# Transposed token tiles moved by 96 bytes in SBUF

**Trace summary.** The page is one execution under the profiler, slowest core; times in us unless marked ns, Lnnn a source line. Parts: engine busy times, 40 slices in busy tenths (PEclk is TensorE's granted clock), DMA queues, the critical chain, the costliest instruction groups (busy, mean ns, idle before and its releaser), DMA issues.

```text
span 439.8 us, 5447 instructions
## 1 busy us (share of the span) xinstructions
PE 420.6 (96%) x1917; PEld 298.6 (68%) x1917; DVE 271.9 (62%) x548; ACT 194.5 (44%) x285; POOL 111.2 (25%) x163
## 2 busy tenths in 40 slices
PE   6999998977999999989999999999999999999996
PEld 2587634435554555568888888887888888888884
DVE  3897755767888898669997245458752222522234
ACT  2794473553554465447885455426431111111110
POOL 3500440000000002010019413252346633333330
PEclk9999999999999999999999999999999999999999
DMA  7999999999999854226739000000000000200002
GB/s 225 411 360 242 267 287 239 265 258 262 240 195 224 288 200 159 95 97 201 257 117 190 1 25 1 0 0 1 0 0 2 0 0 1 95 1 1 1 0 95
DMA packets 60122, 58.34 MB, mean 133 GB/s; under 512 B 39488, under 2 KB 39488, under 8 KB 59072
## 3 DMA queue, kind: packets, MB, share of 16 engines
q1 hardware_dynamic: 58512, 54.86, 44.8%
q10 hardware_dynamic: 1584, 3.15, 2.6%
HBM read 55.88 MB, written 2.11 MB: 132 GB/s over the span
## 4 chain that ended last, share of the span: by engine, by line
PE 84%; DVE 6%; DMA 4%; SPq 3%; issue 2%; ACT 1%; DVEq 0%; ACTq 0%
PE bank L1263 12%; PE bank L1264 11%; PE bank L1265 11%; PE bank L1680 7%; PE bank L1678 7%; PE bank L1664 6%; PE bank L1665 6%; PE bank L1470 5%; PE bank L1456 5%; PE bank L1270 4%; PE bank L1278 4%; DMA ctx<-ctx 3%; PE bank L1439 2%; PE bank L1377 2%; SPq L344 2%
## 5 line engine op out<-in xcount | busy, mean ns | idle before, releaser
L814 ACT ACTIVATE g<-bank,b1c 128x512 f32<-128x512 f32 x32 | 22.0, 688 | 92.0 <-PE bank L1680 92.0
L1243 DVE CAST g_hi<-g 128x512 fp32r<-128x512 f32 x32 | 13.9, 434 | 74.7 <-ACT g L814 74.6
L457 POOL TENSOR_TENSOR ln_rs<-ln_ve,neg_half 128x1 f32<-128x1 f32 x24 | 14.9, 621 | 142.9 <-DVE ln_ve L843 142.5
L1678 PE MATMUL bank<-xt_lo,w1s 128*128 128x512 f32 x128 | 50.8, 397 | 0.0
L1680 PE MATMUL bank<-xt_hi,w1s 128*128 128x512 f32 x128 | 50.7, 396 | 0.0
L1664 PE MATMUL bank<-w2s,g_lo 128*128 128x512 f32 x128 | 50.4, 393 | 0.2 <-DVE g_lo L1245 0.2
L1665 PE MATMUL bank<-w2s,g_hi 128*128 128x512 f32 x128 | 50.0, 391 | 0.0
L504 POOL TENSOR_SCALAR w2s<-w2t 128x512 fp32r<-128x512 int8 x32 | 19.9, 622 | 65.8 <-PE bank L1665 65.8
L524 ACT ACTIVATE xn<-resid,ln_nb,ln_rs 128x512 f32<-128x512 f32 x24 | 19.3, 813 | 26.9 <-POOL ln_nb L459 26.9
L1456 PE MATMUL bank<-mt,qT 128*64 128x512 f32 x128 | 31.0, 605 | 0.0
L1664 PEld LDWEIGHTS bank<-w2s,g_lo 128*128 128x128 f32 x128 | 24.0, 188 | 6.1 <-issue 0.6
(11 more groups left out here) (238 smaller groups left out, 990.0 us busy)
## 6 DMA issues: line engine op xcount, KB each, us to landing
ctx<-ctx SPq DMA_DIRECT2D x10, 1024.0 KB, 12.2
ctxr<-ctx SPq DMA_DIRECT2D x32, 256.0 KB, 8.4
ctxr<-ctx SPq DMA_DIRECT2D x6, 1024.0 KB, 9.0
wab<-w1T SPq DMA_DIRECT2D x4, 1024.0 KB, 10.6
wgraw<-wgT SPq DMA_DIRECT2D x4, 1024.0 KB, 5.5
wst<-w1T SPq DMA_DIRECT2D x4, 1024.0 KB, 4.7
wst<-w2T SPq DMA_DIRECT2D x4, 1024.0 KB, 5.4
wab_late<-w2T ACTq DMA_DIRECT2D x3, 1024.0 KB, 8.8
```

The costliest lines, as they stand in the source:

```text
L814: act.activation(g32[:, n % 2, :], bank[n % 2][:, :], ACT.Gelu, bias=b1c[:, n % FC:n % FC + 1], scale=1.0).then_inc(gelu_ok, 1)
L1678: pe.matmul(bank[n % 2][:, :], w1s[:, n % 2, d, :], xt_lo[:, d, half(n // FC)], start=(d == 0), stop=False)
```

**Timings so far.**

- median of 3 runs: 443.74 us (440.0 to 444.99)
- profiled execution, its span: 439.8 us
- TensorE busy: 420.6 us (96%), 1,917 matmuls
- TensorE weight loads busy (overlap the matmuls): 298.6 us (68%)
- VectorE, ScalarE, GpSimd busy: 271.9, 194.5, 111.2 us
- chain that ended last: TensorE: 84%
- mean granted TensorE clock: 0.999

**Task.**

```python
x = x + xattn(layernorm(x), ctx, top_k=32)   # 16 x 512 context rows; q, k, v, output projection
x = x + wave(layernorm(x))   # q, k, v, gate = x @ Wqkvg.T + b; elu features,
                             # a causal convolution per head, head coupling, gate, output projection
x = x + ffn(layernorm(x))    # ternary(W1): 512 -> 2048, exact gelu, ternary(W2): 2048 -> 512
```

**Modification.** Two tiles that nothing reads or writes are declared: one of 24 words (96 bytes per partition) between `resid` and `xt_hi`, and one of 104 words (416 bytes) behind the small tiles and ahead of the first large region. `xt_hi`, `xt_lo`, the int8 weights with the raw tiles that share their place, and the small tiles (`ident`, `xn`, `mix_hi` and others) thus lie 96 bytes higher. The regions behind them lie 512 bytes higher, so that their offset modulo 512 stays as it was. Instructions, waits and transfers are the same.

```diff
         resid = sb("resid", [P, NT, D])
+        sb("edge_low", [P, 24])
         xt_hi = sb("xt_hi", [P, DC, B * T], F32R)
         xt_lo = sb("xt_lo", [P, DC, B * T], F32R)
...
         winv = sb("winv", [P, 4])
 
 
+        sb("edge_high", [P, 104])
         (ctxr,), (wgraw,), (wk_lo, wgq_lo), (conv, qfT), (wst,) = region(
```

**After the run.** The kernel now needs 1.0% less time.

The changed kernel took 438.81 us (median of 20 runs, 434.62 to 442.71) against 443.44 us before (20 runs); the ratio is 0.9899, interval 0.9869 to 0.9929. The profiled execution spans 436.4 us where the one before spanned 439.8. The ratio is of the runs within 1.5% of the fastest of their kernel, which leaves out 705.67 us before and 442.71 us after.

The account below looks back on a forecast made before the run. TensorE was taken to bound the kernel, busy 420.6 of 439.8 us. Terms of 1.3, 2.4 and 1.3 us summed to 5.0 us, cut to 4.2, giving 439.5 us with a range of 436 to 444.5.

Parts of the forecast that it names:

- The step that carried it: Trace before: wave output, both operands at one offset, 226 ns a product; key and value products 233, query features 234.5.
- the key and value products: Token tiles with key and value weights: 192 products gain 7 ns each, 1.3 us.
- query, feature and gate products: Tokens streamed: 288 products gain about 8 ns each, 2.4 us, query and gate taken at the features' pace.
- the feed-forward stage: 32 steps at up to 0.08 us, 2.6 us; half taken, 1.3 us, since the down products don't move.
- The discount: Gain cut from 5.0 to 4.2 us, as less busy neighbours may explain part of the wave output's pace.
- faster by over 1%: Whole kernel: the change makes it faster by over 1%, chance 0.46.
- within 1%: Whole kernel: the time stays within 1% of before, chance 0.45.
- The rival that was slower: Token products: weight load and stream collide at one offset, 736 products 7 ns slower, 5.2 us more, 449 us; no chance given.
- The rival that made the offset nothing: Wave output's faster pace comes wholly from less busy neighbours, the offset does nothing: 443.7 us; no chance of its own given.

**Why the prediction was right.**

**The main cause.** TensorE's pace depends on where a product's two operands lie in SBUF against each other. With the token tiles and their partners 96 bytes apart modulo 256, products of 512 columns followed each other every 233 to 235 ns; with no difference modulo 256, every 227 to 228 ns. The change took the difference away for 736 products of the token tiles, and the kernel went from 443.44 to 438.81 us. Moving the token tiles alone gave the same 438.76 us; moving the shared regions to the tokens instead gave the same 227 ns with the tokens where they had been; putting the tokens as far from the regions on the other side gave 443.46 us and 234 ns.

The features' first-to-last start and the up products' first-to-last start, worked out from the tile views of each kernel, show it side by side:

| operands apart, bytes modulo 512 | 96 query features, us | feed-forward, first to last up product, us | kernel, us |
|---|---|---|---|
| 96, tokens below (before) | 22.3 | 115.5 | 443.4 |
| 96, tokens above | 22.2 | 116.1 | 443.5 |
| 64, regions moved | 22.2 | 114.7 | 440.5 |
| 128, regions moved | 22.1 | 115.1 | 439.5 |
| 256, tokens moved | 21.5 | 113.3 | 437.7 |
| 0 (the change) | 21.6 | 113.3 | 438.8 |
| 0, tokens moved alone | 21.6 | 113.2 | 438.8 |
| 0, regions moved | 21.6 | 113.3 | 435.0 |

The three kernels with the regions moved are 2 to 4 us shorter than their products alone would make them: their attention stage is shorter, and the granted clock fell in fewer of their runs, which the last section tells.

**The step that carried it** was a comparison inside the trace before: products of the same shape in the same kernel, one kind with operands at one offset at 226 ns, the others with operands 96 bytes apart at 233 to 235. The prediction read the difference as the offset's doing, and it was. The eight products at 226 ns were a fortunate sample of the wave output, whose two operands lie in the shared regions: over 84 of its back-to-back steps the timeline gives 228.8 ns before and 228.3 after, as is right for products whose operands the change leaves at one offset, while 85 steps of the value products went from 233.5 to 227.6.

**The terms.** The prediction priced the key and value products at 1.3 us; the stretch that holds 167 of these 192 went from 45.1 us (183.8 to 228.9) to 44.1 (184.9 to 229.0), so about 1.0. It priced query, feature and gate products at 2.4 us; the query stretch gave 0.5 (23.9 to 49.6 us before, 24.1 to 49.3 after) and features and gate 1.4 (62.0 to 60.6), together 1.9. It priced the feed-forward stage at 1.3, taking half of a gap of 0.08 us a step on the ground that the down products do not move; it gave 2.2 (115.5 to 113.3). Averaged over the stage, the eight up products of a step fell from 1.870 to 1.822 us, which is 1.5 us in 32 steps, about what was priced; but the eight down products fell as well, from 1.839 to 1.817 us, 0.7 us in all, though nothing in their own pair changed. So this term was mis-sized on a reason that failed: the down products, too, were slower where they followed products whose operands were apart. In one step before, the first four of them (from 365.06 us) took 0.93 us and the next four 0.91; how it comes about is not shown. In sum the terms gave 5.1 us against 5.0 predicted, and that agreement is partly luck: the first two were 0.8 us too high and the third 0.9 too low.

**The discount** from 5.0 to 4.2, for quieter neighbours in the wave's stretch, was not called for by the paces; the medians moved 4.6 us, between the two. Much of the spread between runs goes with the granted clock, so it is worth comparing runs at a like clock. At a mean granted clock of 0.998 or more, 12 runs of the kernel before, taken beside the experiments, have a median of 440.4 us and 4 runs of the change 435.4; at 0.996, 6 runs before have 442.7 and 9 of the change 438.5. So the gain is 4 to 5 us at either clock, and the clock is not its cause. In the profiled pair the span shows only 3.4 us, mostly because the attention stage was 1.4 us longer after the change; the granted clock fell to 0.50 in it for some 3 us (see the last section). The measured 1.0% lies on the border between two bands of the forecast, faster by over 1% and within 1%, so the result does not tell those two chances apart.

**The rival that was slower**, a collision of weight load and stream at one offset, predicted 7 ns more a product; at one offset the token products followed each other 5 to 8 ns faster instead. The rival that made the offset nothing, and less busy neighbours all of it, gave 443.7 us; neighbours cannot explain a pace that came and went with a spacer while instructions and transfers stayed the same.

**What is not shown** is the mechanism beneath the pace. The weight load of the next product overlaps the stream of the current one (loads busy 298.6 us, matmuls 420.6), so the two reads may meet in the memory, but the load itself shows 188 ns in the kernels before and after alike, and no run here took the load away. The Trainium skill, in SBUF — State Buffer, section "SBUF: two separate sides", lists a second, independent read port for TensorE's weight loads and says that TensorE never waits on another engine at the SBUF ports. No run here tests the part on other engines. With those ports the pace still changed by 7 ns in 234 when only the distance of the two operands changed, so two ports alone do not make the operands' addresses indifferent.

**What to carry to other kernels.**

On a path where matmuls run back to back, compare the distance from start to start of products of the same shape: a few nanoseconds that go with the tiles and not with the stage point at the tiles' places. Put the streamed and stationary operands at the same offset modulo 256 bytes; a spacer of a few words did it here, where a run of small tiles between the two had set them apart. This was measured for fp32r products of 128x128 by 128x512 on one kernel, and other shapes and types were not tried. Align the small side to the large one only after seeing what else the large tiles' address touches, as the next section shows.

**What was not expected.**

**The context transfers.** Moving the shared regions to the tokens' offset, instead of the tokens, gave 435.02 us (4 runs) against 438.81 for the change (20 runs). Among TensorE's waits after the change (line, waited for, us in total, times, longest) stands the transfer of the context rows:

```profile
PE bank L1441 <- DMA ctx<-ctx: 4.4, 2, 2.7
```

With the regions moved, the longest waits of the same view are these, without it:

```profile
PE bank L1279 <- DMA wkraw<-wk: 4.1, 1, 4.1
PE bank L1271 <- ACT amsb L641: 2.7, 2, 1.7
PE bank L1271 <- DVE xt_lo L849: 1.9, 3, 1.2
```

Offsets here are those of the shared regions, in bytes modulo 512 from the tokens' old place. The waits for context tiles add up to 4.0 us before, and to 4.1, 4.2 and 3.7 in the three runs that moved only the tokens; to 0, 0.3 and 1.0 in the three that moved the regions, to 0, 448 and 128. So all five kernels with the regions at 96 have the wait, and the other three have almost none. The score products show what it is worth on the path (first and last start; before, after the change, and with the regions at 0):

```profile
L1456 PE MATMUL bank<-mt,qT x128: 592/592/644, 51.8 to 165.6; 128*64 128x512 f32 x128
L1458 PE MATMUL bank<-mt,qT x128: 592/592/852, 51.5 to 166.7; 128*64 128x512 f32 x128
L1457 PE MATMUL bank<-mt,qT x128: 592/593/645, 50.9 to 162.8; 128*64 128x512 f32 x128
```

That is 113.8, 115.2 and 111.9 us. The two other kernels with the regions moved took 111.9 and 112.0, the three with only the tokens moved 114.3 to 116.3. So without the wait this stage is about 2 us shorter, not 4: part of the wait comes back as one for `amsb` (2.7, 2.2 and 1.4 us in those three, 0 to 0.9 in the other five).

The four-part context transfers landed in a median of 5.5 us with the regions at 0, of 6.5 at 128 and of 7.8 at 448, against 8.0 to 8.9 in the five kernels with them at 96:

```profile
ctxr<-ctx SPq DMA_DIRECT2D x32, 256.0 KB, 5.5
```

The 1,024 KB transfers that the same list calls `ctx<-ctx` landed earlier only at 0 (8.4 us); at 448 and 128 they landed like the others (10.4 and 10.5 us against 10.2 to 12.2). All three good places are multiples of 64 bytes from the tokens' place, and 96 is not, but which multiple counts was not tried; and each place was seen in one profile.

**The granted clock.** It fell in the attention stage of three of the five profiled kernels that wait for the context rows. After the change (a row of the timeline with the wait ahead of it, and a stretch with its length, TensorE's busy time, granted clock, DMA share and GB/s):

```profile
83.96 1.67 PE L1441 MATMUL bank<-ident,ctx 128*128 128x128 f32 x8 [2.71 <-DMA ctx<-ctx]
84.50:87.50 3.00, 3.00 (x16) 0.50 1.10 336
```

TensorE had stood still for 2.71 us until 83.96, and from 84.5 to 87.5 the granted clock was 0.50, the lower of its two levels (1.2 of 2.4 GHz). With only the tokens moved by 96 or by 192 bytes it fell to 0.50 for a like time, about 1 us after waits of 2.12 and 2.64 us had ended. Before the change, and with the tokens moved by 352 bytes, the clock stayed at 1.00 behind waits of 2.86 and 2.34 us, so such a wait does not always bring it down, and no run shows that it is the cause. In the three kernels without the wait it stayed at 1.00 in this stage.

This changes what the 435.02 us say. The mean granted clock was below 0.998 in 16 of the change's 20 runs, in none of the 14 with the regions at 0 or 128 and in 5 of the 10 at 448. Among runs at 0.998 or more, the change took 434.62 to 435.71 us (4 runs) and the kernel with the regions at 0 took 434.37 to 436.25 (4 runs): no difference to be seen. So the 3.8 us between the two medians go mostly with how often the clock fell; what the shorter wait is worth by itself remains open, and with it how much it helped the runs at 448 and 128, which came out 0.4 to 0.5% ahead of before with slow products.

**The modulus.** The change brought the operands to one offset modulo 512, and 256 proved enough: with the tokens 256 bytes from the regions the query features' two groups shown had 389 ns as smallest, median and largest duration, as with no difference, against medians of 394 to 399 at 64, 96 and 128. Differences below 64 and others between were not tried, and at 64 the gate products were nearly fast, so that only the same offset modulo 256 can be recommended from these runs.
